# Loads for two supers in one DMA, the relu of z on VectorE, and four tiles of every 20 supers fetched row by row

## What was changed

A turn keeps its 16 ring supers and 4 stored ones, which now come in two neighbouring pairs, and a pair is read back in one DMA. The attributes and the `dst` values of two supers are loaded in one DMA each, into four slots in place of two. The first nodes of four supers are read into registers together. The relu of z is done by VectorE, after the one-hot compare, and no longer by ScalarE. Four tiles of the last super of a turn are loaded row by row in place of two: 512 rows, 248 by SyncE and 264 by ScalarE, up to 16 in a step, so GpSimd gathers 124 tiles in a turn and not 126. To make room, `rw`, `sumR` and `sumQ` lie over other tiles.

```diff
@@ -21,15 +21,15 @@
 KS = 36
 KR = 39
 PER = 20
-SPILLED = (1, 6, 11, 16)
+SPILLED = (2, 3, 12, 13)
 RAW = 8
 PRE = tuple(range(24, 80, 8))
 FETCHED = PER - 1
-FT = 2
-ROW_SPLIT = (0, 64, P)
+FT = 4
+ROW_SPLIT = (0, 62, P)
 FROM = (3, 0)
-ROWS = ((8, 8, 8, 8, 8, 8, 8, 8, 8, 8, 8, 8, 8, 8, 8, 8),
-        (8, 8, 8, 8, 8, 8, 8, 8, 8, 8, 8, 8, 8, 8, 8, 8))
+ROWS = ((16, 16, 16, 16, 16, 8, 16, 16, 16, 16, 16, 8, 16, 16, 16, 16, 8),
+        (16, 16, 12, 16, 16, 12, 16, 16, 12, 16, 16, 12, 16, 16, 12, 16, 16, 12))
...
-        eaS = sb("eaS", [KZ, 2, SE], BF16)
-        dlB = sb("dlB", [KB, 2, SE], BF16)
+        eaS = sb("eaS", [KZ, 4, SE], BF16)
+        dlB = sb("dlB", [KB, 4, SE], BF16)
...
-        rw = sb("rw", [C1, 9, C])
-        sumR = sb("sumR", [C, NCH])
-        sumQ = sb("sumQ", [C, NCH])
+        rw = rO[0:C1, 3, SE - 9 * C:SE].rearrange("c (k n) -> c k n", k=9)
+        assert 3 * SE + SE - 9 * C >= NT + TS
+        sumR, sumQ = Hpre[0:C, 0, 0:NCH], Hpre[0:C, 1, 0:NCH]
...
+        def pair_at(i, m):
+
+            return (4 + m) // 2 % 2, PER // 4 * i + (4 + m) // 4 + 1, (4 + m) % 4
+
...
-            def load_ea(s, b):
-                sp.dma_start(eaS[0:KS, b, 0:SE], attrs(s * SE, SE)).then_inc(ea_in[b], 16)
-
-            def load_dl(s, b):
...
+            dloc_flat = dloc_rows.rearrange("(o s) n -> o (s n)", o=1)
+
+            def load_ea(s, at, n=2):
+                half, _, slot = at
+                sp.dma_start(eaS[0:KS, slot:slot + n, :].rearrange("r b n -> r (b n)"), attrs(s * SE, n * SE))\
+                    .then_inc(ea_in[half], 16)
+
+            def load_dl(s, at, n=2):
+                half, _, slot = at
+                sp.dma_start(dlB[:, slot:slot + n, :].rearrange("w b n -> w (b n)"),
+                             dloc_flat[0:1, bass.ds(s * SE, n * SE)].to_broadcast([KB, n * SE])).then_inc(dl_in[half], 16)
+
+            def firsts(s):
+                _, values = nc.values_load_multi_w_load_instructions(
+                    base[0:1, bass.ds(s, 4)], engines=[mybir.EngineType.SP], min_val=0, max_val=N,
+                    skip_runtime_bounds_check_because="dst holds numbers of nodes, N in the padding")
+                return values
...
+            def load_bw(s, b, first=None):
...
             def load_spilled(s):
-                sp.dma_start(Gs[:, :], spill[bass.ds(s, 1), :, :].rearrange("o p n -> (o p) n")).then_inc(gs_in, 16)
+                sp.dma_start(Gs[:, :, :], spill[bass.ds(s, 2), :, :].rearrange("s p n -> p s n")).then_inc(gs_in, 16)
...
-                    sp.wait_ge(z_done, n - 1)
-                    load_ea(s, b)
-                    sp.wait_ge(oht_done, n - 1)
-                    load_dl(s, b)
+                    if u % 2 == 0:
+                        sp.wait_ge(z_done, n - 2)
+                        load_ea(s, pair_at(i, u))
+                        sp.wait_ge(oht_done, n - 2)
+                        load_dl(s, pair_at(i, u))
                     sp.wait_ge(hmm_done, n - 1)
-                    load_bw(s, b)
-                    if spilled_step(u + 1):
+                    if not spilled_step(u) and ring_step(u) % 4 == 0:
+                        group = firsts(s)
+                    load_bw(s, b, None if spilled_step(u) else group[ring_step(u) % 4])
+                    if spilled_step(u + 1) and u % 2:
                         sp.wait_ge(hpre_done, n - 2)
                         load_spilled(super_at(i, u + 1))
                     fetch_rows(sp, 0, mybir.EngineType.SP, i, u)
...
-            def relz(s, b):
-                act.wait_ge(z_done, s + 1)
-                act.activation(rE[0:C, b, :], ps[0:C, 0:2, :].rearrange("c b n -> c (b n)"), ACT.Relu)\
-                    .then_inc(relz_done, 1)
-
...
-                        relz(n + 1, 1 - b)
...
-            def zmm(s, b, n):
-
-                pe.wait_ge(ea_in[b], n * 16)
+            def zmm(at):
+                half, n, slot = at
+                pe.wait_ge(ea_in[half], n * 16)
                 for k in range(2):
-                    last = pe.matmul(ps[0:C, k, :], weS[:, :], eaS[:, b, 512 * k:512 * k + 512],
+                    last = pe.matmul(ps[0:C, k, :], weS[:, :], eaS[:, slot, 512 * k:512 * k + 512],
                                      start=True, stop=True)
                 last.then_inc(z_done, 1)
...
                         n, b, raw_u = PER * i + 3 + u, (u + 1) % 2, raw and spilled_step(u)
                         pe.wait_ge(relz_done, n + 1)
                         if raw_u:
-                            pe.wait_ge(gs_in, 16 * (super_at(i, u) + 1))
-                            xt_tiles()
+                            pe.wait_ge(gs_in, 16 * (2 * i + SPILLED.index(u) // 2 + 1))
+                            xt_tiles(u % 2)
                             pe.wait_ge(sadd_done, 2 * n - 4)
                             scat(n - 1, 1 - b)
                             pe.wait_ge(xt_copied, super_at(i, u) + 1)
-                        zmm(n + 1, 1 - b, turn_at(i, u + 1))
+                        zmm(pair_at(i, u + 1))
...
-            def oht(s, b, n):
-                dve.wait_ge(dl_in[b], n * 16)
-                dve.tensor_tensor(OHT[:, b, :], dlB[:, b, :],
+            def oht(b, at):
+                half, n, slot = at
+                dve.wait_ge(dl_in[half], n * 16)
+                dve.tensor_tensor(OHT[:, b, :], dlB[:, slot, :],
                                   ps[0:KB, 7 - b, IW + W:IW + W + 1].to_broadcast([KB, SE]), ALU.is_equal)\
                     .then_inc(oht_done, 1)
+
+            def relz(s, b):
+                dve.wait_ge(z_done, s + 1)
+                dve.tensor_scalar(rE[0:C, b, :], ps[0:C, 0:2, :].rearrange("c b n -> c (b n)"), 0.0, None, ALU.max)\
+                    .then_inc(relz_done, 1)
...
                         dve.wait_ge(sadd_done, 2 * n - 4)
                         sadd(n - 2, b, super_at(i, u - 2))
                         dve.wait_ge(hmm_done, n)
-                        oht(n + 1, 1 - b, turn_at(i, u + 1))
+                        oht(1 - b, pair_at(i, u + 1))
+                        relz(n + 1, 1 - b)
                         dve.wait_ge(hx_done, n - 1)
                         if raw and spilled_step(u):
                             hpre_raw(n, b)
                         elif spilled_step(u):
-                            dve.wait_ge(gs_in, 16 * (super_at(i, u) + 1))
-                            hpre(n, b, None)
+                            dve.wait_ge(gs_in, 16 * (2 * i + SPILLED.index(u) // 2 + 1))
+                            hpre(n, b, None, u % 2)
```

More of the change, by code:

```diff
@@ L97, in gnn_kernel @@
         G = sb("G", [P, RS, TS * C])
-        Gs = sb("Gs", [P, TS * C])
+        Gs = sb("Gs", [P, 2, TS * C])
         pidx = sb("pidx", [1, P], I32)
@@ L115, in gnn_kernel @@
         idx = sb("idx", [P, 2], I32)
-        base = sb("base", [1, NS + 1], I32)
+        base = sb("base", [1, NS + 2], I32)[0:1, 1:NS + 2]
         ident = sb("ident", [P, P])
@@ L498, in _ @@
                 sp.wait_ge(spilled[b], 16 * (NE // RS))
-            def load_ea(s, b):
-                sp.dma_start(eaS[0:KS, b, 0:SE], attrs(s * SE, SE)).then_inc(ea_in[b], 16)
-            def load_dl(s, b):
[L505 to L509, removed]
+            dloc_flat = dloc_rows.rearrange("(o s) n -> o (s n)", o=1)
[13 more added lines that the diff above has]
+            def load_bw(s, b, first=None):
+                if first is None:
+                    first = sp.value_load(base[0:1, bass.ds(s, 1)], min_val=0, max_val=N)
                 sp.dma_start(Bw[:, b, :], tabB[bass.ds(first * 3, KB), :]).then_inc(bw_in[b], 16)
             def load_spilled(s):
-                sp.dma_start(Gs[:, :], spill[bass.ds(s, 1), :, :].rearrange("o p n -> (o p) n")).then_inc(gs_in, 16)
+                sp.dma_start(Gs[:, :, :], spill[bass.ds(s, 2), :, :].rearrange("s p n -> p s n")).then_inc(gs_in, 16)
             sp.wait_ge(ea_zero_set, 2)
@@ L520, in _ @@
                 sp.wait_ge(b_out[k], 16 * len(range(k, QB, 3)))
+            load_ea(NE, pair_at(0, -3), 1)
+            load_dl(NE, pair_at(0, -3), 1)
+            load_ea(NE + 1, pair_at(0, -2))
+            load_dl(NE + 1, pair_at(0, -2))
             for n in range(3):
[L522 to L527, removed]
                 if n == 2:
@@ L546, in _ @@
                     fetch_rows(sp, 0, mybir.EngineType.SP, i, u)
[L548 to L551, removed]
+            sp.wait_ge(z_done, NS - 2)
+            load_ea(NS, pair_at(NIT, 0), 1)
+            sp.wait_ge(oht_done, NS - 2)
+            load_dl(NS, pair_at(NIT, 0), 1)
             sp.wait_ge(flag_done, 1)
@@ L578, in _ @@
                 sp.wait_ge(y_out[k], 16 * (QT + (k == 0)))
-            sp.wait_ge(ea_in[1], 16 * turn_at(NIT, 0))
-            sp.wait_ge(dl_in[1], 16 * turn_at(NIT, 0))
+            sp.wait_ge(ea_in[0], 16 * pair_at(NIT, 0)[1])
+            sp.wait_ge(dl_in[0], 16 * pair_at(NIT, 0)[1])
         @block.gpsimd
@@ L719, in _ @@
                 load_attrs(k)
```

(43 more changed lines are left out.)

## The program it belongs to

```python
def _mlp(h, W, b, gamma, beta):
    h = relu(h @ W + b)
    mu = mean(h, axis=0)
    var = mean(square(h - mu), axis=0)
    return gamma * (h - mu) * rsqrt(var + EPS) + beta
node_feat = _mlp(x, W_node, b_node, g_node, beta_node)
edge_feat = _mlp(edge_attr, W_edge, b_edge, g_edge, beta_edge)
message = concatenate([x[src], x[dst], edge_feat], axis=1)
message = _mlp(message, W_msg, b_msg, g_msg, beta_msg)
agg = segment_sum(message, dst, num_segments=N)
out = _layernorm(x + agg + node_feat)
```

## Where the time went without the edit

| what | value |
| --- | --- |
| measured time, median of 3 runs (lowest to highest) | 4080.35 us (4079.96 to 4081.14) |
| the profiled execution's own time; its span | 4078.59 us; 4076.2 us |
| TensorE busy, GpSimd busy | 3225.1 us (79%), 3033.8 us (74%) |
| VectorE busy, ScalarE busy | 1805.6 us (44%), 1282.1 us (31%) |
| chain that ended last, by engine | POOL 61%, issue 23%, PE 6% |
| relu of z on ScalarE, 404 times; relu of h, 403 times | 1018 ns each; 846 ns each |
| one-row loads on SyncE; on ScalarE | 2560; 2560 |

### Its profile

How to read it: one execution, slowest core, us unless ns; L and a number is a source line. 1 busy time by engine, 2 the same in 40 slices (tenths; PEclk the granted TensorE clock), 3 DMA queues, 4 the chain that set the end, 5 groups by cost and what they waited for, 6 DMA issues and landing times.

```text
span 4076.2 us, 80154 instructions
## 1 busy us (share of the span) xinstructions
PE 3225.1 (79%) x18852; PEld 2716.0 (67%) x18852; DVE 1805.6 (44%) x3397; ACT 1282.1 (31%) x1874; POOL 3033.8 (74%) x3237
## 2 busy tenths in 40 slices
PE   6788888178888878788787888877788777778787
PEld 5452222078887777777777777877777777777776
DVE  3769999233343333333333333333333333333335
ACT  0638998122222222222222222222222222222224
POOL 7777777777777777777777777777777777777774
PEclk9999999988888787787877877778877888887876
DMA  7855555334344344343433434444343444443432
GB/s 219 301 152 145 143 142 143 110 92 99 88 104 100 88 97 99 89 97 90 96 95 93 97 93 97 97 94 97 93 96 90 96 96 94 97 93 96 96 92 63
DMA packets 296579, 444.10 MB, mean 109 GB/s; under 512 B 139682, under 2 KB 149212, under 8 KB 291844
## 3 DMA queue, kind: packets, MB, share of 16 engines
q1 hardware_dynamic: 181805, 250.37, 20.9%
q0 software_dynamic: 101664, 156.36, 19.7%
q10 hardware_dynamic: 12652, 32.64, 3.1%
HBM read 379.74 MB, written 59.30 MB: 108 GB/s over the span
## 4 chain that ended last, share of the span: by engine, by line
POOL 61%; issue 23%; PE 6%; SPq 4%; DMA 2%; DVE 1%; ACTq 1%; ACT 1%; DVEq 0%; POOLq 0%
POOL G L606 61%; PE ps L922 2%; SPq L361 1%; PE ps L933 1%; DMA G<-tabA,idx_all 1%; ACTq L361 1%; PE ps L842 1%; DMA eaS<-pieces 1%; SPq L399 1%; DVE Hpre L1172 1%; PE ps L906 1%; PE ps L1000 0%; SPq L356 0%; PE ps L925 0%; PE ps L924 0%
## 5 line engine op out<-in xcount | busy, mean ns | idle before, releaser
L606 POOL DMA_INDIRECT G<-tabA,idx_all x3113 | 2937.2, 944 | 970.0 <-issue 964.8
L922 PEld LDWEIGHTS ps<-w3p,rO 97*128 97x128 f32 x6448 | 1233.0, 231 | 73.3 <-issue 21.7
L922 PE MATMUL ps<-w3p,rO 97*128 97x96 f32 x6448 | 1264.5, 334 | 0.0
L933 PE MATMUL ps<-HXb 128*97 128x137 f32 x6448 | 1116.3, 341 | 181.1 <-DVE gacc L1199 160.2
L933 PEld LDWEIGHTS ps<-HXb 128*97 128x97 f32 x6448 | 1029.9, 210 | 204.6 <-DVE gacc L1199 181.4
L1172 DVE TENSOR_TENSOR Hpre<-ps,G 128x768 f32<-128x768 f32 x303 | 290.2, 958 | 1424.5 <-DMA G<-tabA,idx_all 1162.8
L735 ACT ACTIVATE rO<-ps 96x1024 f32<-96x1024 f32 x404 | 411.2, 1018 | 1167.0 <-issue 851.2
L742 ACT ACTIVATE HXb<-Hpre 128x768 f32<-128x768 f32 x403 | 341.1, 846 | 1312.1 <-DVE Hpre L1172 1083.9
L925 PE MATMUL ps<-Bw,rO 120*128 120x96 bf16 x3224 | 743.5, 231 | 0.0
L906 PE MATMUL ps<-eaS,weS 96*96 96x512 bf16 x808 | 291.1, 447 | 501.1 <-DMA eaS<-pieces 300.2
L1159 DVE TENSOR_TENSOR rO<-dlB,ps 120x1024 bf16<-120x1024 bf16 x404 | 491.0, 1215 | 155.9 <-DMA dlB<-dloc_rows 155.7
(11 more groups left out here) (134 smaller groups left out, 1076.4 us busy)
## 6 DMA issues: line engine op xcount, KB each, us to landing
dlB<-dloc_rows SPq DMA_DIRECT2D x404, 240.0 KB
G<-tabA,idx_all POOLq DMA_INDIRECT x3113
GX<-tabA ACTq DMA_DIRECT2D x2560, 0.4 KB
GX<-tabA SPq DMA_DIRECT2D x2560, 0.4 KB
spill<-G SPq DMA_DIRECT2D x80, 384.0 KB, 3.6
Gs<-spill SPq DMA_DIRECT2D x80, 384.0 KB
room<-pieces ACTq DMA_DIRECT2D x101, 288.0 KB
eaS<-pieces SPq DMA_DIRECT2D x404, 72.0 KB
```

What stands on the lines that cost most here:

```text
L606: pool.indirect_dma_start(G[:, s % RS, t * C:(t + 1) * C], None, table, bass.IndirectOffsetOnAxis(ap=idx_all[:, s * TS + t:s * TS + t + 1] ...
L922: pe.matmul(o, rE[:, b, t * P:(t + 1) * P], w3p[:, :], start=True, stop=False)
L933: last = pe.matmul(ps[0:C1, 6 + b, 0:HX], HXb[:, b, t, 0:C1], HXb[:, b, t, :], start=(t == 0), stop=(t == TS - 1))
```

## Timing with the edit

Slower: a run takes 17.9% more time than it did.

The changed kernel took 4812.18 us (median of 4; 4808.49 to 4815.17), the kernel before 4080.72 us beside it: a ratio of 1.1792, 95% interval 1.1772 to 1.1813. The forecast was 4031 us.

What follows compares the result with a forecast made beforehand. GpSimd was taken to bound the kernel, issuing one gather every 1.25 us. Over 20 turns 40 fewer gathers, 40 x 1.25 = 50 us, come off the kernel before, giving 4031 us, 8 times in 10 between 4025 and 4046.

Steps and rivals of the forecast that it cites:

- GpSimd bounds the kernel, and 40 gathers less are worth 50 us: GpSimd's gather queue: one gather every 1.25 us, so 40 fewer save 50 us; a turn shrinks from 157.5 to 155.0 us.
- SyncE needs 117 us of a turn's 155, and register loads and waits fit into the remaining 37 us: SyncE's queue, per turn: known DMAs take 117 of 155 us, leaving 37 us for register loads and waits.
- The sum of 117 us: SyncE's loads per turn: 248 rows 97 us, attribute and dst loads 13 us, table loads 7 us.
- Waits must fit into the turn as well: SyncE's queue: its waits, together with register loads, must fit into the remaining 37 us of a 155 us turn.
- The ring of ten supers lets GpSimd run on: GpSimd's ring, ten supers deep: consumers fall some two steps behind after two stored supers, yet GpSimd was expected not to stop.
- ScalarE has room for 264 rows, VectorE for the relu of z: ScalarE, per turn: 264 rows 101 us plus relus of h 17 us make 118 us; VectorE has room for relu of z.
- The strongest way to the other side: SyncE's rows stretch from 0.39 to 0.56 us, its turn takes 159 us, the ring fills: near 4110 us; chance of slower 0.08.

## Review

### Why the prediction was wrong

The forecast was 4031 us, a gain of 50 us; the kernel took 4812.18 us in place of 4080.72. The main cause is the time that SyncE's queue needs to issue its 248 one-row loads a turn (20 supers). By the trace it was occupied, which is a turn less its waits for other engines, for 165.4 us, where GpSimd needs 155.0 us for its gathers of a turn. With half of SyncE's rows left out the same kernel took 4026.92 us; with half of ScalarE's left out, 4773.77 us (one run each).

- **GpSimd bounds the kernel, and 40 gathers less are worth 50 us.** Right where GpSimd still bounds it: once SyncE had half of its rows, a turn took 155.2 us, as forecast, and the kernel 4026.92 us, 58 us under the kernel before beside it (4084.93 us).
- **SyncE needs 117 us of a turn's 155, and register loads and waits fit into the remaining 37 us.** This step failed. SyncE was occupied for 165.4 us of a turn of 195.1 us and waited for 29.7 us. The sum of 117 us left out whole kinds of work. In the changed kernel rows stand 0.41 us apart (248 x 0.41 = 102 us, where I had divided a burst of eight by eight and got 97), and each of 17 bursts begins with a register load, 1.23 us in the median and 0.8 us for the three bursts of eight (20 us); the table, attribute and `dst` loads make the 20 us that I had. These are 142 us; the trace shows in the other 23 us first-node loads (eight of 0.45 to 0.48 us), the turn's end (some 2.6 us) and the small address instructions between DMAs. The register loads had been given no price, though the trace before had one, 0.75 us for eight rows. It had the better number too: there SyncE waited 401.1 us in 19 turns of 157.8 us, so it was occupied for 136.7 us and had 21 us a turn to spare, and the change added 120 rows. With the whole change but two tiles row by row SyncE was occupied for 107.2 us: the paired loads and first nodes saved 29.5 us, and the added rows cost 58.2 us.
- **Waits must fit into the turn as well.** They no longer did. A turn was 40.1 us longer than GpSimd's 155.0: 10.4 us of that is occupancy above GpSimd's pace, and 29.7 us are waits, which had cost nothing while SyncE had time to spare (50.7 us of them with two tiles row by row, at 4090.87 us). SyncE may prepare only about two supers ahead, so where it has few rows it waits, and it can't use that time later: added up by step over 19 turns of the trace, 19.6 of the 29.7 us come ahead of the first rows of a turn, and 7.8 us right after its two bursts of eight in mid-turn. With the rows spread over 19 steps in bursts of 12 and 16 its waits fell to 13.5 us a turn and the kernel took 4509.24 us. Moving the attribute and `dst` loads ahead of the rows gave 4684.66 us by itself, and 4471.03 us with the spread. Even then a turn took 177.7 us, of which SyncE was occupied for 166.7 us. So the order was worth up to 17.4 us a turn; the occupancy alone, 165 to 167 us in each order with quick register loads, is more than the 157.8 us of a turn before. Of the last 11.0 us of waits 6.8 lie at the start of a turn, behind the one pair of loads that was not moved; that this pair brings them is not tested.
- **The ring of ten supers lets GpSimd run on.** Wrong: in 800 us of the changed kernel GpSimd stood still for 160.0 us until ScalarE freed a slot. A ring carries a delay, and not a consumer that is slower on average.

```profile
POOL G L623 <- ACTq L755: 160.0, 36, 19.3
```

- **ScalarE has room for 264 rows, VectorE for the relu of z.** Right: with half of SyncE's rows gone, all 264 on ScalarE and the relu on VectorE, a turn ran at GpSimd's 155.2 us. Half of ScalarE's rows were worth 38 us of the 731, in a single run.
- **The strongest way to the other side** (SyncE's turn stretched past GpSimd's until the ring fills) was the right mechanism with a wrong size. It let SyncE's turn reach 159 us and the kernel 4110 us, at a chance of 0.08. The turn reached 195.1 us: the occupancy alone was 165.4 us, and the waits came on top of it.

TensorE's granted clock, a mean over stretches at 2.4 and at 1.2 GHz, fell too, from 0.81 to 0.73 in the 19 turns, and over the whole run a message matmul grew from 334 to 370 ns. TensorE had idled more, waiting for loads (1009.8 us before the matmuls of z); between 2455 and 2460 us of the trace, for example, it worked for 0.36 us at a granted clock of 1.00, and from 2460 to 2465 us the clock was 0.53. With half of SyncE's rows gone the clock was 0.85. So I take the lower clock for an effect of the late loads; how much it lengthens what SyncE waits for, no run shows.

### What to carry to other kernels

Measure the room on an issuing queue as the turn less its waits, and not as the sum of the DMAs that one knows of: beside the row, table, attribute and `dst` loads, SyncE's register loads, address instructions and the turn's end took 43 us of its 165 here. When work leaves the engine that sets the pace, ask how long the engine that takes it is occupied per turn; here 2.5 us of gathers were bought with 58 us of one queue. The ring of ten supers did not absorb that, and order took back waits alone. Once a queue is occupied for longer than the pace, each of its waits adds to the turn.

### What the runs showed of the hardware

A register load of several values depends on where they stand. With 13 rows in each step, 14 of the 19 loads of a turn took 2.9 us in the median, the other five 1.2 us. SyncE's timeline of that run shows it:

```profile
2696.56 0.42 SPq L529 DMA_DIRECT2D Gs<-spill  x1
2698.76 5.37 SPq L361 DMA_DIRECT2D GX<-tabA  x13
...
2706.89 0.37 SPq L526 DMA_DIRECT2D Bw<-tabB  x1
2710.43 5.62 SPq L361 DMA_DIRECT2D GX<-tabA  x13
2717.19 0.36 SPq L526 DMA_DIRECT2D Bw<-tabB  x1
2720.65 5.22 SPq L361 DMA_DIRECT2D GX<-tabA  x13
...
2727.78 0.33 SPq L526 DMA_DIRECT2D Bw<-tabB  x1
2731.26 5.20 SPq L361 DMA_DIRECT2D GX<-tabA  x13
2736.72 0.33 SPq L526 DMA_DIRECT2D Bw<-tabB  x1
2738.54 1.45 SPq L361 DMA_DIRECT2D GX<-tabA  x3
```

The bursts begin at rows 0, 13, 26, 39 and 52 of the list; the time from the DMA ahead to the first row is 1.8, 3.2, 3.1, 3.2 and 1.5 us. It is short only where the start is a multiple of four, so 26, an even start, is slow as well. Over all 20 turns no load from such a start took more than 1.42 us, and no other one less than 2.86 us. With bursts of 12 and 16, which all start at multiples of four, the median load was 1.02 us.

The time also grows with the number of values: on SyncE a load of 8 took 0.75 us in the median in the kernel before, and one of 16 took 1.2 us. The Trainium skill, DMA: Bandwidth & Descriptors, section "Latency and other measured facts", gives a `tensor_load` a floor of about 600 ns. The traces here go below it: with half of SyncE's rows the shortest load of row numbers took 552 ns, and SyncE's loads of a single first node in the changed kernel took 435 to 577 ns, 447 in the median.
